# The last feed-forward's up weights in a place of their own, and the last projections in three PSUM banks

### What is the reference?

```python
x = x + 0.5 * ffn0(layernorm(x))        # ternary weights, 704 inner
x = x + attention(layernorm(x))         # 16 heads, window 64, differential softmax
x = x + 0.5 * ffn0(layernorm(x))
x = x + 0.5 * ffn1(layernorm(x))        # weights looked up in a table of 16, 688 inner
x = x + delta_rule(layernorm(x))        # 16 heads, head size 128
x = x + 0.5 * ffn1(layernorm(x))

def ffn1(x):
    gate, up = x @ lut[gate_idx].T, x @ lut[up_idx].T
    return (silu(gate) * up) @ lut[down_idx].T

def delta_rule(x):                      # o: gated recurrence over 1024 steps, per head
    ...
    o = o * rsqrt(mean(o * o) + 1e-6) * norm_w * sigmoid(g2)
    return o.reshape(B, T, 16 * 128) @ Wo
```

### Which lines change?

The up weights of the last feed-forward get an SBUF place of their own behind the delta rule's tiles (`WU3`), and their load is issued ahead of the delta rule, with a semaphore of its own; its down weights are loaded where they were. The four projections of the last pair go to banks 7, 5, 4 and 7, and the first of them no longer names the second turn's read in its list of waits (its wait for the bank itself stays). The three fillers ahead of the third projection go, and twelve fillers, not six, stand ahead of the turn of the last normalised rows.

```diff
--- before.py
+++ after.py
@@ -31,7 +31,7 @@
 MT = 6
 TILES = [MT - 1, *range(MT - 1)]
 LUTN = 16
-W_COUNT = 48, 48, 80, 112
+W_COUNT = 48, 48, 80, 96
 FAR = 2.0 ** 100
 PENS = 4
 TERMS = (1, 1, 1, 1, 1, 1, 2, 2, 1, 1, 1, 1, 2)
@@ -171,9 +171,16 @@
     return [(g, t // 2) for g, t, half in out_parts(p - 1) if t % 2 and half]
 
 
-def banks_of(step):
+def project_bank(n, j):
+
+    return (7, 5, 4, 7)[j] if n == H - 1 else 7
+
+
+def banks_of(step, n=0):
 
     what = step[0]
+    if what == "project":
+        return (project_bank(n, step[1]),)
     if what in ("piece", "gate", "norm"):
         return (step[1] % 2,)
     if what == "norm_q":
@@ -192,13 +199,13 @@
         return (5,)
     if what == "final":
         return (6,)
-    if what in ("keys", "turn_out", "project"):
+    if what in ("keys", "turn_out"):
         return (7,)
     return ()
 
 
 FILL = {(0, "piece", 7): 14, (1, "piece", 7): 14, (0, "level", 0, 1): 14, (1, "piece", 4): 8, (0, "left", 4, 0): 20,
-        (H - 1, "turn_out", 0): 12, (H - 1, "turn_out", 1): 3, (H - 1, "project", 2): 3}
+        (H - 1, "turn_out", 0): 12, (H - 1, "turn_out", 1): 3}
 FILL.update({(H - 1, what, c): 1 for what in ("predict", "solve", "update") for c in range(2, NT)})
 
 
@@ -220,7 +227,7 @@
                 self.count[(engine, n, *step)] = seen[step[0]]
         seen = collections.Counter()
         for n, step in self.queue["pe"]:
-            for b in banks_of(step):
+            for b in banks_of(step, n):
                 self.turns[(b, n, *step)] = seen[b]
                 seen[b] += 1
         self.uses = seen
@@ -412,6 +419,8 @@
         blk_in = nc.dram_tensor("block_scratch", (64, BLK * BLK), F32, kind="Internal").ap()
         blk_y = nc.dram_tensor("inverse_scratch", (64, BLK * BLK), F32, kind="Internal").ap()
         blk_x = nc.dram_tensor("inverse_turned_scratch", (64, BLK * BLK), F32, kind="Internal").ap()
+        WU3 = A.take(2 * KC * F1)
+        WU3R = WU3.rearrange("p (w k f) -> p w k f", w=2, k=KC)
         assert A.at <= arena.shape[1] - DR_EARLY, A.at
         x_in_sem = [sem(f"x_loaded{i}") for i in range(2)]
         const_loaded = sem("const_loaded")
@@ -420,7 +429,7 @@
         ln_stat, ln_aggr, ln_eps = sem("ln_stat"), sem("ln_aggr"), sem("ln_eps")
         ln_rstd, ln_xn = sem("ln_rstd"), sem("ln_xn")
         ln_turned, xt_ready = sem("ln_turned"), sem("xt_ready")
-        w_loaded = sem("ffn_w_loaded")
+        w_loaded, up3_loaded = sem("ffn_w_loaded"), sem("ffn3_up_loaded")
         gate_done, up_done, silu_done, h_done = sem("gate_done"), sem("up_done"), sem("silu_done"), sem("h_done")
         down_done, y_scaled = sem("down_done"), sem("y_scaled")
         idx_loaded, idx_next, lut_away, lut_acc, w1_saved = sem("idx_loaded"), sem("idx_next"), sem("lut_away"), sem("lut_acc"), sem("w1_saved")
@@ -496,7 +505,8 @@
             def load_ffn(f):
 
                 if f:
-                    sp.dma_start(WU1, w1_dram[:, 0:UP1]).then_inc(w_loaded, 16)
+                    if f == 2:
+                        sp.dma_start(WU1, w1_dram[:, 0:UP1]).then_inc(w_loaded, 16)
                     sp.dma_start(WD1, w1_dram[:, UP1:]).then_inc(w_loaded, 16)
                     return
                 sp.dma_start(WU, f0_up).then_inc(w_loaded, 16)
@@ -585,6 +595,7 @@
                     head(n, n)
                     gate_weights(n, n)
                     pair(n, n)
+                sp.dma_start(WU3, w1_dram[:, 0:UP1]).then_inc(up3_loaded, 16)
                 sp.wait_ge(beta_row, 2)
                 sp.dma_start(beta_dram, BROW[0:H]).then_inc(beta_stored, 16)
                 sp.wait_ge(dr_set, 2)
@@ -710,7 +721,7 @@
                             for w in range(2):
                                 to = slice(64 * w, 64 * w + rows)
                                 last = pe.matmul(bank[2 * w + n % 2][to, :],
-                                                 (WU if f < 2 else WU1R)[:, w, k, m * P:m * P + rows],
+                                                 (WU, WU, WU1R, WU3R)[f][:, w, k, m * P:m * P + rows],
                                                  XT[:, k, hf * HALF:(hf + 1) * HALF], start=(k == 0), stop=(k == KC - 1))
                                 if k == KC - 1:
                                     last.then_inc((gate_done, up_done)[w], 1)
@@ -727,6 +738,8 @@
                 fw = F0 if f < 2 else F1
                 n = 2 * f + hf
                 pe.wait_ge(h_done, (n + 1) * MT)
+                if f == 3:
+                    pe.wait_ge(w_loaded, W_COUNT[f])
                 for pair in range(2):
                     if f < 2:
                         wait(pe, y_scaled, 2 * n + pair - 1)
@@ -743,7 +756,10 @@
             def ffn(f, u):
                 if f == 2:
                     keep(0, 18)
-                pe.wait_ge(w_loaded, W_COUNT[f])
+                if f == 3:
+                    pe.wait_ge(up3_loaded, 16)
+                else:
+                    pe.wait_ge(w_loaded, W_COUNT[f])
                 ffn_up(f, u, 0, range(MT))
                 ln_turn(u, 1)
                 ffn_up(f, u, 1, range(2))
@@ -1068,17 +1084,19 @@
 
                 fill(n, "project", j)
                 q = n // 2 % 2
+                b = project_bank(n, j)
                 pe.wait_ge(dr_wo[q], 16 * (n // 4 + 1))
                 for m in (n - 1, n):
                     for gr in range(2):
-                        pe.wait_ge(free[7], read(7, m, "turn_out", gr))
-                use(7, n, "project", j)
+                        if (m, gr, j) != (H - 1, 1, 0):
+                            pe.wait_ge(free[7], read(7, m, "turn_out", gr))
+                use(b, n, "project", j)
                 for i in range(2):
                     t = 2 * j + i
                     for r in range(2):
-                        last = pe.matmul(bank[7][:, i * D:(i + 1) * D], OP[:, r, t * P:(t + 1) * P], KD_WO[:, q, r, :],
+                        last = pe.matmul(bank[b][:, i * D:(i + 1) * D], OP[:, r, t * P:(t + 1) * P], KD_WO[:, q, r, :],
                                          start=(r == 0), stop=(r == 1))
-                last.then_inc(full[7], 1)
+                last.then_inc(full[b], 1)
 
             def delta_rule():
                 dr_prelude()
@@ -1103,7 +1121,7 @@
             if count > 4:
                 delta_rule()
             if count > 5:
-                keep(2, 6)
+                keep(2, 12)
                 ln_turn(5, 0)
                 ffn(3, 5)
 
@@ -1531,7 +1549,8 @@
                         last.then_inc(lut_acc, 1)
 
             def ffn(f, u):
-                dve.wait_ge(w_loaded, W_COUNT[f])
+                if f < 3:
+                    dve.wait_ge(w_loaded, W_COUNT[f])
                 for q in range(MT):
                     ffn_hidden(f, 0, [q])
                     look_up(f, terms(q))
@@ -1824,12 +1843,13 @@
                     gated(slice(HALF - 1, S - 1), slice(0, HALF)).then_inc(free[7], 1)
 
             def dr_project(n, par, j):
-                dve.wait_ge(full[7], turn(7, n, "project", j) + 1)
+                b = project_bank(n, j)
+                dve.wait_ge(full[b], turn(b, n, "project", j) + 1)
                 wait(dve, free[7], read(7, n - 2, "project", j))
                 x = X[:, 2 * j:2 * j + 2, :]
-                dve.tensor_tensor(x, bank[7][:].rearrange("p (t d) -> p t d", t=2), x, ALU.add).then_inc(free[7], 1)
+                dve.tensor_tensor(x, bank[b][:].rearrange("p (t d) -> p t d", t=2), x, ALU.add).then_inc(free[b], 1)
                 if n == H - 1:
-                    dve.wait_ge(free[7], read(7, n, "project", j))
+                    dve.wait_ge(free[b], read(b, n, "project", j))
                     dve.memset(TICK[:, 26 + j:27 + j], 0.0).then_inc(x_ready, 1)
                     if j == 1 and count > 5:
                         ln_stats(5, 0)
```

### What does the profiler show before the change?

The page is one execution under the profiler, slowest core; times in us unless marked ns, Lnnn a source line. Parts: engine busy times, 40 slices in busy tenths (PEclk is TensorE's granted clock), DMA queues, the critical chain, the costliest instruction groups (busy, mean ns, idle before and its releaser), DMA issues. The chain is left out here.

```text
span 1603.0 us, 41748 instructions
## 1 busy us (share of the span) xinstructions
PE 1402.7 (88%) x15104; PEld 931.1 (58%) x15104; DVE 1199.3 (75%) x3775; ACT 1019.8 (64%) x2716; POOL 41.2 (3%) x49
## 2 busy tenths in 40 slices
PE   6897889979899878888989989988989989978788
PEld 2544556665456346656756766665666667566634
DVE  6867888966822497888888888898988988984221
ACT  5627978985610565877767787686787777754220
POOL 0000000000000000000000000000000000000000
PEclk9999999989999999999999999999999999979999
DMA  4034000000030011121211212212121221200010
GB/s 169 0 100 114 13 21 22 2 2 0 1 135 0 28 40 43 18 66 52 70 20 57 65 20 64 60 23 60 58 63 19 68 55 25 51 26 15 0 56 26
DMA packets 128489, 69.30 MB, mean 43 GB/s; under 512 B 104464, under 2 KB 115984, under 8 KB 127264
## 3 DMA queue, kind: packets, MB, share of 16 engines
q1 hardware_dynamic: 128288, 66.64, 15.5%
HBM read 51.36 MB, written 6.98 MB: 36 GB/s over the span
## 5 line engine op out<-in xcount | busy, mean ns | idle before, releaser
L1675 DVE SCALAR_TENSOR_TENSOR arena<-arena 128x1024 f32<-128x1024 f32 x144 | 183.1, 1281 | 19.6 <-ACT arena L1245 19.3
L892 PE MATMUL bank<-xt,arena 128*128 128x512 f32 x384 | 184.0, 611 | 9.3 <-ACT arena L1237 7.7
L1754 DVE TENSOR_TENSOR arena<-arena 128x512 f32<-128x512 f32 x224 | 155.4, 694 | 7.4 <-PE bank L948 2.7
L720 PE MATMUL bank<-xt,arena 128*128 128x512 f32 x320 | 141.5, 598 | 3.8 <-DVE arena L1488 3.8
L1244 ACT COPY arena<-bank 128x512 f32<-128x512 f32 x96 | 56.2, 586 | 93.8 <-PE bank L892 92.3
L892 PEld LDWEIGHTS bank<-xt,arena 128*128 128x128 f32 x384 | 69.0, 196 | 72.1 <-issue 71.9
L720 PEld LDWEIGHTS bank<-xt,arena 128*128 128x128 f32 x320 | 60.0, 191 | 84.8 <-issue 84.6
L948 PEld LDWEIGHTS bank<-arena 128*32 128x32 f32 x5120 | 58.7, 113 | 77.1 <-issue 66.0
L739 PE MATMUL bank<-arena 128*128 128x256 f32 (+2 forms) x384 | 95.6, 395 | 6.2 <-DVE arena L1488 5.3
L1174 ACT ACTIVATE arena<-arena 128x128 f32<-128x128 f32 x256 | 99.6, 393 | 0.0
L948 PE MATMUL bank<-arena 128*32 128x32 f32 x5120 | 73.9, 202 | 27.1 <-DVE arena L1756 18.2
(11 more groups left out here) (170 smaller groups left out, 3307.3 us busy)
## 6 DMA issues: line engine op xcount, KB each, us to landing
arena<-d_w SPq DMA_DIRECT2D x16, 519.0 KB, 6.6
arena<-beta_scratch SPq DMA_DIRECT2D x16, 512.0 KB, 6.0
arena<-zero_scratch SPq DMA_DIRECT2D x14, 512.0 KB, 4.8
arena<-arena SPq DMA_DIRECT2D x64, 64.0 KB, 2.5
arena<-zero_scratch SPq DMA_DIRECT2D x15, 256.0 KB, 2.9
arena<-arena SPq DMA_DIRECT2D x12, 256.0 KB, 3.8
arena<-w_scratch SPq DMA_DIRECT2D x2, 1376.0 KB, 6.2
arena<-f_idx SPq DMA_DIRECT2D x2, 1072.0 KB, 8.4
```

The costliest lines, as they stand in the source:

```text
L720: last = pe.matmul(bank[2 * w + n % 2][0:rows, :], (WU if f < 2 else WU1R)[:, w, k, m * P:m * P + rows], XT[:, k, hf * HALF:(hf + 1) * HAL ...
L892: last = pe.matmul(bank[b][:], DW[:, par, c:c + P], XT[:, k, rhs], start=(k == 0), stop=(k == KC - 1))
L1675: dve.scalar_tensor_tensor(out=CT[:, x], in0=RAW[:, x, 3 - j:3 - j + S], scalar=DW[:, par, tap:tap + 1], in1=CT[:, x], op0=ALU.mult, op1=A ...
L1754: dve.tensor_tensor(kq, kq, left, ALU.mult)
```

### How long did it take before?

| | us |
|---|---|
| time, median of 3 (lowest, highest) | 1602.77 (1600.35, 1605.79) |
| profiled execution, time | 1604.8 |
| profiled execution, span | 1603.0 |
| TensorE busy | 1402.7 (88%) |
| VectorE busy | 1199.3 (75%) |
| ScalarE busy | 1019.8 (64%) |
| DMA queue 1, its packets' time | 15.5% of 16 engines' span |

### Faster or slower?

New time over old: 0.990, so faster.

| | before | after | ratio |
|---|---|---|---|
| first comparison, 5 runs each, median | 1605.79 us (1600.35 to 1609.10) | 1590.93 us (1587.09 to 1593.15) | 0.990, 95% interval 0.9871 to 0.9929 |
| second comparison, 35 and 12 runs, median | 1606.78 us (1598.19 to 1614.78) | 1596.38 us (1587.29 to 1606.68) | 0.9941, 95% interval 0.9913 to 0.9969 |
| span of the profiled execution | 1603.0 us | 1585.3 us | |

The kernel is faster. The first comparison makes it 1.0% by the ratio (16 us; the two medians are 14.9 us apart), the second, with more runs, 0.6% (0.0059 x 1606.78 = 9.5 us).

What follows compares the result with a forecast made beforehand. One chain was taken to order the work: the last projection's sum releases the weight loads, and the last feed-forward's first matmul waits for up weights. Savings 5.0 + 2.4 + 1.7 = 9.2 us gave 1593.5 us, range 1590.0 to 1597.5.

Steps and rivals of the forecast that it cites:

- The wait for the load: First matmul of the last feed-forward: its wait for up weights, behind turned activations already ready, goes with the early load; 5.0 us.
- The down weights: Last feed-forward: still loaded late, but first read some 28 us later, so they cost nothing.
- The clock behind the idle stretch: Last feed-forward's first eight matmul passes: 3.65 us at 1.2 GHz becomes 1.92 with TensorE idle only about 2 us; 1.7 us.
- The projections in several banks: Last four projections: 1.81 us each instead of 2.84 apart, so turned activations are ready at 1523.0, not 1525.46; 2.4 us.
- The twelve fillers: Ahead of the last normalised rows' turn: they hold TensorE to 1521.2, later than the rows at about 1520.5.
- The shorter list of waits of the first projection: First of the last projections: brings nothing, as it stays in bank 7 and waits for the second turn's read anyway.
- The size of the whole: Whole kernel: 9.2 us less, to 1593.5 us, with chances 0.92 faster, 0.06 the same, 0.02 slower.
- the three terms: Last projections and feed-forward: 5.0 us for the load wait, 2.4 for the projections, 1.7 for the clock.

### Why the prediction had the mechanism right and the size of the first comparison wrong

**The main cause.** The kernel is faster because the last feed-forward no longer waits for its up weights. With them loaded ahead of the delta rule, and the last four projections left in one PSUM bank, the first matmul of that feed-forward came 15.5 us behind VectorE's last read of the delta rule's turned outputs (the last turn's read) and not 20.5, its first eight passes took 1.92 us at a granted clock of 2.4 GHz and not 3.65 us at 1.2 GHz, and it went from the last head's statistics (GpSimd's one instruction per head of the delta rule) to the end in 91.5 us and not 98.5: 7.0 us of the 10.1 that the early load and the projections' new banks and fillers together take off there. That kernel's ratio was 0.9950 (0.9925 to 0.9975).

**The wait for the load: 5.0 us forecast, 5.0 us measured.** The forecast took it from the turned activations (the normalised rows, transposed on TensorE), ready 5.0 us ahead of the weights, and 20.5 - 15.5 = 5.0 us is what the early load alone took off. The down weights, still loaded late, show in no wait: in the chain of waits the down projection follows the up projection without a DMA.

**The clock behind the idle stretch: 1.7 us forecast, 1.8 to 3.0 us measured.** The forecast took only the feed-forward's first eight passes. They took 3.65 us before, 3.66 us with the banks alone (TensorE idle for the load again, granted clock 0.50) and 1.92 us in both kernels that use the early load, 1.7 us less as forecast. But the forty passes behind them took 17.61 and 18.59 us in the two profiles of before and 17.36 us with the early load in use, so that the eight and the forty together cost 2.0 and 3.0 us more; 1.8 is the least of five profiles with the late load. TensorE stood idle for 0.8 us ahead of the feed-forward in the kernel after, where the forecast had about 2 us. The Trainium skill, page "TensorE: Matmul & The Clock Gate", Part 1, says that the clock falls to 1.2 GHz when TensorE is idle and comes back once it is busy; the traces agree, with 0.50 behind 5.7 us of idle and 1.00 behind 0.8 us.

**The projections in several banks: 2.4 us forecast, 3.2 us measured.** This term was sized too small: the feed-forward starts 12.4 us behind the last turn's read with both edits (1514.70 - 1502.34), and 15.5 us with the early load alone. The forecast gave the four projections 4 x 1.81 = 7.24 us, the twelve fillers ahead of the turn 3.0 us, and 1.82 us from there to the turned rows. The four took 6.99 us (1503.23 to 1510.22), the turn started 2.67 us behind the fillers' start (1512.89), and the turned rows were there 1.71 us later (1513.53 + 1.07 = 1514.60): 0.7 us less in all. The Trainium skill, page "Perfetto Trace Analysis", section "Matmuls", says that independent groups of matmuls should rotate through banks so that one's read overlaps the next one's matmuls; the trace agrees, with 1.75 us from one projection to the next in place of 2.84.

**The twelve fillers do bind,** as forecast, but only by 0.3 us: they start at 1510.22 and take 2.84 us, the turn starts at 1512.89, and the rows were ready at 1512.61. With six fillers and the projections in one bank (the early load alone) the clock stayed at 2.4 GHz too; six with the projections in several banks weren't tried.

**The shorter list of waits of the first projection brings next to nothing,** as forecast: the projection stays in the bank of the second turn, behind that turn in the order, and in the trace it starts 0.14 us behind VectorE's read of it (1502.34 + 0.75, start at 1503.23). In the four profiles without this edit it is 0.24 us, in the four with it 0.14, so the edit may be worth 0.1 us.

**The size of the whole: 9.2 us forecast; 16 us in the first comparison, 9.5 us in the second.** The step that failed is the sum of the three terms (5.0 + 2.4 + 1.7 = 9.2 us) taken for the whole difference, with a range of 7.5 us around it: it put at nothing how far executions of one program differ ahead of the change. That the median after, 1590.93 us, lies within the range of 1590.0 to 1597.5 us is luck: the kernel before took 1605.79 us in that comparison and not the 1602.77 us that the forecast started from, from which the same 14.9 us lead to 1587.9. Behind the last head the profiled executions differ by 10.1 us (9.2 forecast; the banks gave 0.8 us more and the forty passes 0.25 us). The spans of the first pair of profiled executions, 1603.0 and 1585.3 us, are 17.7 us apart; the other 7.6 us of these lie ahead of the last head's statistics, nearly all in the delta rule, and runs of one program differ there as much: the kernel before, profiled twice, reached its last head's statistics at 1504.5 and at 1515.3 us, the kernel after at 1497.0 and at 1500.7. In 12 runs against 35 the ratio was 0.9941 (0.9913 to 0.9969), which holds the forecast's 9.2 us (0.9943); the first comparison's interval, 0.9871 to 0.9929, from five runs each, does not. The five runs after of the first comparison all had a high mean granted clock, 0.971 to 0.977; of the twelve of the second, seven had 0.969 or less, down to 0.961, and none of these took less than 1595.29 us. The forecast's starting point, 1602.77 us, was the median of three runs, where 35 runs gave 1606.78.

**Where the 7.6 us were.** Two heads of the delta rule hold 5.3 of them. The statistics at both ends of the first of them, before:

```profile
790.27 1.63 POOL L1418 TENSOR_TENSOR arena<-arena,minus_half 128x8 f32<-128x8 f32 x1 [55.75 <-DVE arena L1807]
848.96 1.63 POOL L1418 TENSOR_TENSOR arena<-arena,minus_half 128x8 f32<-128x8 f32 x1 [57.05 <-DVE arena L1807]
```

and after:

```profile
789.29 1.64 POOL L1436 TENSOR_TENSOR arena<-arena,minus_half 128x8 f32<-128x8 f32 x1 [55.74 <-DVE arena L1826]
845.26 1.63 POOL L1436 TENSOR_TENSOR arena<-arena,minus_half 128x8 f32<-128x8 f32 x1 [54.34 <-DVE arena L1826]
```

From head to head it is 58.7 us before and 56.0 after, and in the other (statistics at 1019.63 and 1077.48 before, 1015.47 and 1070.71 after) 57.9 and 55.2. The granted clock of these stretches (stretch and length; busy us and instructions of PE, PEld, DVE, ACT and POOL; granted clock; DMA share; GB/s), before:

```profile
790.00:850.00 60.00, 53.71 (x753) 36.99 (x749) 49.31 (x139) 42.56 (x98) 2.67 (x2) 0.89 0.18 45
1020.00:1080.00 60.00, 52.10 (x822) 36.23 (x812) 51.53 (x147) 44.65 (x102) 2.90 (x2) 0.97 0.18 45
```

and after:

```profile
790.00:850.00 60.00, 53.07 (x861) 37.94 (x865) 52.83 (x149) 46.10 (x107) 2.55 (x2) 0.97 0.19 49
1020.00:1080.00 60.00, 53.31 (x859) 36.93 (x857) 53.58 (x154) 46.96 (x112) 1.63 (x1) 1.00 0.26 72
```

In both the slower execution has the lower clock: 0.89 against 0.97, and 0.97 against 1.00. The runs bear this out, as a correlation: of the 35 runs of the kernel before, the four with a mean granted clock of 0.973 or more took 1598.19 to 1602.69 us, and the twelve with 0.965 or less took 1606.78 to 1614.78 us. That the clock is the cause of all 7.6 us is argued from this, not shown; what is shown is that one program spreads by more. What stays open is whether the early load itself gives a little in the delta rule: with it added to the kernel before and used by nobody, the ratio was 0.9984 (0.9961 to 1.0007) and 0.9979 (0.9947 to 1.0011). It stays open too why the three profiles with the projections in several banks reached the last head at 1497.0 to 1500.7 us and the five others at 1504.5 to 1515.3. The edit acts only behind that point. The whole gain in the second comparison, 9.5 us (5.0 to 14.0 by the interval), is no more than the 10.1 us found behind it, so a further gain ahead of it isn't seen, but one of a few us isn't excluded.

### What carries over to other kernels?

A load whose release is the last result ahead of its consumer costs its landing time less what can be done meanwhile, and the slow clock behind the idle stretch on top (5.0 and 1.8 to 3.0 us here); a spare 11 KB per partition, filled ahead of a long stage, takes both away. Giving neighbouring results banks of their own, on the chain that releases such a load, leaves the wait for the load as long and moves it earlier; it brought 3.3 us with the load late and 3.2 us with it early, so the two gains add up. When the median of a few runs moves by more than the sum from the rows, divide the trace at the point where the change begins to act before looking for a hidden effect, compare the mean granted clocks of the runs on both sides, and profile the same program twice.

### What did the runs show of the hardware that was not expected?

One program on one core differed by 16.6 us between executions (1598.19 to 1614.78 us, 35 runs of the kernel before), and its profiles by 10.8 us at one and the same instruction of the delta rule. Where TensorE's clock falls to 1.2 GHz in it is not the same from execution to execution. One and the same head of the delta rule, from one head's statistics to the next one's, in the first and then in the second profile of before:

```profile
848.96:907.53 58.57, 55.00 (x809) 39.95 (x810) 51.66 (x142) 43.01 (x99) 1.63 (x1) 1.00 0.19 51
```

```profile
845.54:908.11 62.57, 58.43 (x810) 43.11 (x810) 51.88 (x142) 43.04 (x99) 1.64 (x2) 0.93 0.18 47
```

The instructions are the same and VectorE and ScalarE are busy for as long (51.7 and 51.9 us, 43.0 and 43.0 us), but at a granted clock of 0.93 and not 1.00 TensorE is busy for 3.4 us more and the head takes 4.0 us longer. In the second profile of the kernel after, where this head had a clock of 1.00, it took 57.2 us, and in that of the early load alone, at 0.93, 62.1 us.

The Trainium skill, page "TensorE: Matmul & The Clock Gate", Part 1, calls the gate's moment of change run-variable, as its window doesn't start with the kernel; that the place of the low stretches differs between executions agrees with it, and that this is their cause no run here shows.
